# First attention's scores: two products over 128 rows become three over 64 rows, the heads of a pair alternating

**Profiler page.** One profiled execution on the slowest core, in us unless ns is written; L12 is line 12 of the kernel. 1 busy time (PEld: TensorE's weight loads), 2 busy tenths in 40 slices (PEclk: granted clock), 3 DMA queues, 4 the chain that ended last, 5 costly groups with the idle time before them and its releaser, 6 DMA issues. The chain is left out here.

```text
span 1176.9 us, 17965 instructions; the slowest of 8 cores (1167.9 to 1176.9 us)
## 1 busy us (share of the span) xinstructions
PE 1040.9 (88%) x6848; PEld 780.5 (66%) x6848; DVE 575.1 (49%) x1187; ACT 667.1 (57%) x851; POOL 343.1 (29%) x353
## 2 busy tenths in 40 slices
PE   0689999999999999971999999797999999999485
PEld 0569999999999999870799899696323232322354
DVE  5665666666666665333565554498003113040286
ACT  1365565655555555312743553154898989898231
POOL 3456555555555555212210010033000000000031
PEclk9999999999999999885899999899999999999788
DMA  7100000000000000004000000048557364430000
GB/s 211 52 11 14 10 10 10 10 11 10 10 10 11 11 5 1 1 3 110 1 1 1 1 1 1 1 139 204 121 99 98 55 95 64 63 56 8 18 1 18
DMA packets 38822, 45.82 MB, mean 39 GB/s; under 512 B 4800, under 2 KB 30400, under 8 KB 38720
## 3 DMA queue, kind: packets, MB, share of 16 engines
q1 hardware_dynamic: 38720, 44.49, 18.3%
HBM read 36.87 MB, written 7.60 MB: 38 GB/s over the span
## 5 line engine op out<-in xcount | busy, mean ns | idle before, releaser
L2104 ACT ACTIVATE probs<-scores 128x1536 f32<-128x1536 f32 x171 | 239.2, 1448 | 21.7 <-PE scores L2055 13.8
L436 PE MATMUL pf_out<-f_values,f_probs 128*128 128x65 f32 x1536 | 184.5, 274 | 0.0
L436 PEld LDWEIGHTS pf_out<-f_values,f_probs 128*128 128x128 f32 x1536 | 183.3, 194 | 0.0
L480 ACT ACTIVATE f_probs<-pf_scores 128x768 f32<-128x768 f32 (+2 forms) x136 | 105.3, 774 | 132.4 <-PE pf_scores L421 128.6
L317 POOL TENSOR_TENSOR f_probs<-f_probs,seen 128x512 f32<-128x512 f32 x128 | 146.3, 1163 | 36.8 <-ACT f_probs L480 36.6
L2071 PE MATMUL out_strips<-probs,V_all 128*32 128x512 f32 x1024 | 136.4, 605 | 0.0
L2055 PE MATMUL scores<-query_rows,key_rows 112*128 112x512 bf16 x448 | 116.6, 382 | 0.0
L2055 PEld LDWEIGHTS scores<-query_rows,key_rows 112*128 112x128 bf16 x448 | 33.2, 97 | 119.0 <-ACT probs L2104 97.2
L421 PE MATMUL pf_scores<-queries_high,f_key_parts 128*128 128x384 f32 (+2 forms) x272 | 99.5, 368 | 9.3 <-ACT f_probs L480 6.7
L2115 DVE COPY strips<-out_strips 128x512 f32<-128x512 f32 x4 | 2.8, 691 | 197.6 <-PE out_strips L2071 197.6
L421 PE MATMUL pf_scores<-queries_low,f_key_parts 128*128 128x384 f32 (+2 forms) x272 | 90.3, 334 | 0.0
(11 more groups left out here) (221 smaller groups left out, 2201.4 us busy)
## 6 DMA issues: line engine op xcount, KB each, us to landing
key_rows<-k_parts SPq DMA_DIRECT2D x96, 128.0 KB, 5.2
k_parts<-parts SPq DMA_DIRECT2D x16, 384.0 KB, 5.2
f_turns<-in_turned SPq DMA_DIRECT2D x34, 128.0 KB, 2.1
X<-in_x SPq DMA_DIRECT2D x8, 512.0 KB, 11.1
query_rows<-q_parts SPq DMA_DIRECT2D x48, 64.0 KB
ffn_weights<-in_w SPq DMA_DIRECT2D x2, 1024.0 KB, 10.6
key_rows<-in_kpos SPq DMA_DIRECT2D x16, 128.0 KB, 3.2
slope_diag<-in_sdiag SPq DMA_DIRECT2D x4, 384.0 KB
```

What stands on the lines that cost most here:

```text
L436: mm = pe.matmul(outs[:, h//4, h%4, :], probs[:, n%4, h, w%3, :], values[:, n%VALUE_SLOTS, h, :], start=b == 0, stop=b == 2, skip_group_ch ...
L480: act.activation(probs[:, n%4, 2*pair:2*pair+2, slots[0]:slots[-1]+1, :].rearrange("p h s q -> p h (s q)"), p_scores[:, :, slots[0]*P:(slo ...
L2104: act.activation(probs[:, n%4, 0:(end-first)*BANK], scores[:, n%2, 0:end-first, :].rearrange("p a b -> p (a b)"), ACT.Exp).then_inc(exps_d ...
```

**Starting point.**

| | before |
|---|---|
| time, median of 3 runs | 1180.37 us (1179.83 to 1181.52) |
| profiled execution: span of the slowest core | 1176.9 us |
| TensorE busy in it | 1040.9 us, 88% |
| weight loads (PEld) | 780.5 us, 66% |
| ScalarE busy | 667.1 us, 57% |
| VectorE busy | 575.1 us, 49% |
| GpSimd busy | 343.1 us, 29% |
| first attention, from about 36 to 520 us: score products (L421) | 544, 99.5 + 90.3 us busy |

**Task.**

```python
xn = (x - mu) * rsqrt(var + LN_EPS) * ln_g + ln_b
qk, v = split(xn @ w_qkv.T, 2)                 # keys and queries from the same qk
bq = rotate_and_scale(to_buckets(qk) * dh**-0.5)
bk = rotate_and_scale(look_around(to_buckets(qk)))
sim = einsum('bwie,bwje->bwij', bq, bk)        # masked to the 128 tokens on each side
out = einsum('bwij,bwje->bwie', softmax(sim), bv)
x = layernorm(x + out @ w_out.T)
```

**Patch.** Keys are held like the queries, high and low part in tensors of their own with head 0 of each pair on rows 0 to 63 and head 1 on rows 64 to 127. The repeat of the high queries, the zeros of the low ones and their semaphore are gone. Copies and subtractions of a position are one instruction over 128 rows instead of two over 64. The scores of a pair are six products over 64 rows instead of four over 128, and the heads alternate; each head writes its own PSUM bank, as before.

```diff
-        keys = sb("f_key_parts", [P, 3, PAIRS, 2, P], F32R)
-        queries_high = sb("queries_high", [P, PAIRS, 2, 3, P], F32R)
-        queries_low = sb("queries_low", [P, PAIRS, 2, 3, P], F32R)
+        keys_high = sb("keys_high", [P, 3, PAIRS, P], F32R)
+        keys_low = sb("keys_low", [P, 3, PAIRS, P], F32R)
+        queries_high = sb("queries_high", [P, PAIRS, 3, P], F32R)
+        queries_low = sb("queries_low", [P, PAIRS, 3, P], F32R)
...
-            pool.memset(queries_low[:, :, :, :, :].bitcast(F32), 0.0).then_inc(cleared, 1)
...
-                for head in range(2):
-                    for m, queries in enumerate((queries_high, queries_low)):
-                        mm = pe.matmul(p_scores[:, head, q], keys[:, n%3, pair, head, :],
-                                queries[:, pair, head].rearrange("p s q -> p (s q)")[:, q], start=m == 0, stop=m == 1)
+                for m, (keys, queries) in enumerate(((keys_high, queries_high), (keys_high, queries_low), (keys_low, queries_high))):
+                    for head in range(2):
+                        mm = pe.matmul(p_scores[:, head, q], keys[own(head), n%3, pair, :],
+                                queries[own(head), pair].rearrange("p s q -> p (s q)")[:, q], start=m == 0, stop=m == 2)
...
-                for head in range(2):
-                    ins = act.copy(keys[own(head), n%3, :, head, :], p_turn[own(head)])
-                ins.then_inc(keys_high_ready, 1)
+                act.copy(keys_high[:, n%3, :, :], p_turn[:, :, :]).then_inc(keys_high_ready, 1)
...
-                for head in range(2):
-                    ins = act.copy(queries_high[own(head), :, head, w%3, :], p_turn[own(head)])
-                ins.then_inc(queries_high_ready, 1)
-
-                act.wait_ge(queries_high_ready, w)
-                for head in range(2):
-                    act.copy(queries_high[other(head), :, head, w%3, :],
-                            queries_high[own(head), :, head, w%3, :].bitcast(F32)).then_inc(queries_repeated, 1)
+                act.copy(queries_high[:, :, w%3, :], p_turn[:, :, :]).then_inc(queries_high_ready, 1)
...
-                for head in range(2):
-                    ins = dve.tensor_tensor(keys[other(head), n%3, :, head, :], p_turn[own(head)],
-                            keys[own(head), n%3, :, head, :].bitcast(F32), ALU.subtract)
-                ins.then_inc(keys_low_ready, 1)
+                dve.tensor_tensor(keys_low[:, n%3, :, :], p_turn[:, :, :], keys_high[:, n%3, :, :].bitcast(F32),
+                        ALU.subtract).then_inc(keys_low_ready, 1)
...
-                for head in range(2):
-                    ins = dve.tensor_tensor(queries_low[own(head), :, head, w%3, :], p_turn[own(head)],
-                            queries_high[own(head), :, head, w%3, :].bitcast(F32), ALU.subtract)
-                ins.then_inc(queries_low_ready, 1)
+                dve.tensor_tensor(queries_low[:, :, w%3, :], p_turn[:, :, :], queries_high[:, :, w%3, :].bitcast(F32),
+                        ALU.subtract).then_inc(queries_low_ready, 1)
```

More of the change, by code:

```diff
@@ L215, in windowed_attention @@
         query_rows = sb("f_queries", [P, 2, INNER])
-        keys = sb("f_key_parts", [P, 3, PAIRS, 2, P], F32R)
-        queries_high = sb("queries_high", [P, PAIRS, 2, 3, P], F32R)
-        queries_low = sb("queries_low", [P, PAIRS, 2, 3, P], F32R)
+        keys_high = sb("keys_high", [P, 3, PAIRS, P], F32R)
+        keys_low = sb("keys_low", [P, 3, PAIRS, P], F32R)
+        queries_high = sb("queries_high", [P, PAIRS, 3, P], F32R)
+        queries_low = sb("queries_low", [P, PAIRS, 3, P], F32R)
         own = lambda head: slice(64*head, 64*head+64)
-        other = lambda head: own(1-head)
         probs = sb("f_probs", [P, 4, L0_HEADS, 3, P])
@@ L258, in windowed_attention @@
         queries_low_ready = sem("l_queries_low")
-        queries_repeated = sem("l_queries_repeated")
         scored = sem("l_scored")
@@ L411, in score @@
                     pe.wait_ge(keys_low_ready, n+1)
-                    pe.wait_ge(queries_repeated, 2*ws[-1])
+                    pe.wait_ge(queries_high_ready, ws[-1])
                     pe.wait_ge(queries_low_ready, ws[-1])
@@ L561, in keys_part @@
                 if n >= 3: dve.wait_ge(scored, 4*(n-2))
-                for head in range(2):
-                    ins = dve.tensor_tensor(keys[other(head), n%3, :, head, :], p_turn[own(head)],
-                            keys[own(head), n%3, :, head, :].bitcast(F32), ALU.subtract)
-                ins.then_inc(keys_low_ready, 1)
+                dve.tensor_tensor(keys_low[:, n%3, :, :], p_turn[:, :, :], keys_high[:, n%3, :, :].bitcast(F32),
+                        ALU.subtract).then_inc(keys_low_ready, 1)
             def queries_part(w):
                 dve.wait_ge(queries_high_ready, w)
-                if w == 1: dve.wait_ge(cleared, 2)
                 if w >= 4: dve.wait_ge(scored, 4*(w-1))
-                for head in range(2):
-                    ins = dve.tensor_tensor(queries_low[own(head), :, head, w%3, :], p_turn[own(head)],
-                            queries_high[own(head), :, head, w%3, :].bitcast(F32), ALU.subtract)
-                ins.then_inc(queries_low_ready, 1)
+                dve.tensor_tensor(queries_low[:, :, w%3, :], p_turn[:, :, :], queries_high[:, :, w%3, :].bitcast(F32),
+                        ALU.subtract).then_inc(queries_low_ready, 1)
             def out_part(w):
```

**Forecast.** The prediction took TensorE alone to bound the first attention's steady state: overlap gains against switch costs gave -2 us in the middle, and the ramp saved 4 us. About 6 us less made 1174 us, range 1155 to 1216.

**Outcome.** Change in run time: +0.51%.

The changed kernel took 1185.4 us (median), the kernel before 1179.54 us in the same comparison: ratio 1.0051, with a 95% interval from 1.0038 to 1.0064. It is slower, by some 6 us. Executions in which the four cores of a die ran at a clearly lower clock, here one of six with 1324.7 us at 0.81, are left out of all ratios. The profiled execution took 1185.02 us, its slowest core spans 1183.2 us.

A forecast was written before the change was run, and what follows sets the result against it.

The forecast's parts named there:

- TensorE alone sets the pace in the middle, so what ScalarE and VectorE save counts only in the ramp.: First attention, 300 to 400 us: TensorE busy all 100 us, ScalarE 58, VectorE 62; in the ramp TensorE busy 18.17 of 24.
- If the halves work at once, 24 products cost the time of 12, 0.7 us less.: First attention's scores, per position: 24 half-row products at 0.17 us, overlapped, take 2.1 us where 16 whole ones cost 2.8.
- serial halves: Strongest way to end slower: half-row products don't overlap, 1.4 us more a position, 33 times, less the ramp: some 1222 us.
- A switch costs 0.06 to 0.1 us, eight of them 0.5 to 0.8 us a position.: TensorE in the first attention: price of each change between divided and whole array, taken from the second attention's products.
- the prediction's own pitch of 0.23 us a product: Second attention: 0.17 us scaled to 512 columns; eight products would need 1.84 us but took 1.00, so array parts overlap.
- The milder way to end slower: First attention: a switch exposes the 0.19 us weight load, as no load is drawn ahead across it; about 1188 us.
- About 4 us saved in the ramp.: First attention's six or so ramp positions: ScalarE's repeat and half the remaining copies and subtractions go, 4 us saved.
- The sum: Whole kernel: steady state -6 to +3 us over some 33 positions, middle -2, plus 4 us saved in the ramp; 1174 us.

**Why the prediction was wrong.**

The main cause of the measured slowdown, 1179.5 to 1185.4 us (ratio 1.0051), is that TensorE enters and leaves the divided array (two halves of 64 rows) four times in each window position of the first attention, once for each pair of heads, and each time pays 0.35 us for both borders. Three products a pair over 64 rows took 14.56 us a position where three over 128 rows took 13.17, with the same count of instructions, so the division alone costs 1.39 us. The streaming time that it saves is half of that: the time of one product a pair, 0.70 us a position (13.87 us with four whole products a pair, 13.17 with three).

- "TensorE alone sets the pace in the middle, so what ScalarE and VectorE save counts only in the ramp." Half right. TensorE stayed without idle time, but the merged copies alone, beside four whole products a pair, shortened a position from 14.04 to 13.87 us: ScalarE's key copies, 1.18 us in two, had held up an exponential that TensorE waited for, 0.13 us in each position. The busy share of 100% hid it. Beside the divided products the same copies are worth nothing in the middle (14.59 us with the old ones and with the new ones), since these products start later anyway.
- "If the halves work at once, 24 products cost the time of 12, 0.7 us less." Right: pairs of products, one on each half, follow each other at 0.18 us, and putting three products on the second half beside three on the first cost 0.03 us a position. I had named serial halves as the strongest way to a slower kernel, 1222 us; that did not happen.
- "A switch costs 0.06 to 0.1 us, eight of them 0.5 to 0.8 us a position." This is the step that failed. Measured: 0.35 us for entering and leaving, 0.18 and 0.17 us in the mean of the four pairs, 1.4 us a position. I took the price from the second attention, where three whole bf16 products in front of strips took 0.75 us for 0.69, and that holds the delay of one start only. The cost sits in two starts on each side. On entering, behind the projection, the first product starts 0.08 us late, with its own weight load beside it and none ahead, and the second, whose load could not run ahead either, 0.10 us late; on leaving it is 0.08 and 0.06 us. The same rows of the second attention had a warning in them: eight strips took 1.00 us there, and the trace has them start four at a time, so that by the prediction's own pitch of 0.23 us a product two such turns would need 0.46. The half microsecond between them was left out of the price; no run shows what it is.
- The milder way to end slower that the prediction named, a border that exposes the weight load of 0.19 us, about 1188 us, is the mechanism that came true. Loads run one product ahead while the division stays as it is, and across a border none runs for 0.36 us on entering and 0.25 on leaving. Its figure of 1188, near the measured 1185.4, is in part luck: 0.19 us at each of eight borders less the 0.7 saved is 0.8 us a position, some 27 us over 33 positions, less 4 in the ramp, about 1204. Dividing the products alone did cost 0.72 us a position, near that 0.8, but the 0.17 us of the held-up exponential came off, and so did what the merged copies saved at the end of the attention, two terms that the prediction put at nothing. With the old copies left in place the divided products took 1199.7 us. The Trainium skill, "TensorEngine Tiling (Array Packing)", section "Key Properties", says that changing the tiling mode, not just the tile, drains TensorE. The late starts on both sides agree with it; the 0.35 us is what both borders cost in all, and how much of it is drain and how much exposed load the runs do not show apart.
- "About 4 us saved in the ramp." Nearly right, 5.1 us on core 2 and 5.3 in the mean of the eight, and the copies do it: with the merged copies and four whole products a pair the ramp is as short (60.4 us for 65.6 on core 2). Not foreseen was the end of the attention, 4.4 us on core 2 and 2.0 in the mean: the last query window's chain of copies had stopped TensorE for 1.9 us, and on six of eight cores the granted clock had then fallen, to 0.63 over 10 us on core 2. With the merged copies the wait is 0.4 us and the clock stays full there, though on three cores it fell later, from 516 us on.
- The sum was -2 in the middle and -4 in the ramp, 1174 us. Measured it is, in the mean of the eight cores, +14.1 in the middle (0.55 us a position), -5.3 in the ramp, -2.0 at the end and -0.3 in the rest: +6.6 us of span, +6 for the kernel. The 0.55 are +0.72 from dividing the products with the new copies in place (13.87 to 14.59) less the 0.17 that the copies had been worth; with the old copies in place the division costs 0.55 and the copies then add nothing.

As a two by two table of ratios to the kernel before: whole products with old copies 1, with new copies 0.9859; divided products with old copies 1.0150, with new copies 1.0051. The copies are the good half of this change: they bring back 1.0 of the 1.5% that the division costs with the old copies.

**What to carry to other kernels.**

Halving the rows of a product pays only if the products of one visit to the divided array save more than the two borders cost: here 0.17 us of streaming saved against 0.35 us, four times a position. To gain, by an estimate from these two numbers, a visit would have to save more than two whole stretches of 384 columns by overlap, or several visits would have to be joined into one; neither was run. And when a change joins two ideas, time each alone: the merged copies without the divided array were worth 1.4%, though ScalarE, which they spare, was only 58% busy.

**What the runs showed of the hardware.**

- The two halves take their products independently. With the program's order changed from alternating heads to one head's three and then the other's, the first and the fourth product still ran together, and a position took 14.61 us for 14.59. The Trainium skill, "TensorE: Matmul & The Clock Gate", section "Part 3: Packing small matmuls", has matmuls start in strict program order; this run shows otherwise for products on different halves, and the measurement decides.
- Entering and leaving the divided array cost 0.35 us together with fp32r weights of 128 columns, independent of whether one half or both are used (14.56 and 14.59 us a position).
- In the kernel before, a stop of TensorE of 1.9 us after some 410 us at the full clock was followed by a fall of the granted clock on six of eight cores, on core 2 to 0.63 over 10 us. On cores 4 and 7 the same stop was followed by none, and their spans were the two shortest. Where the copies were merged and the wait was 0.4 us, no core of the changed kernel lost the clock at that place, but three of them did later, from 516 us on. With three whole products a pair three cores lost it ahead of the attention's end. With three products on one half the clock fell in the ramp on all eight cores and near the end on five, with no longer wait at the end than in the changed kernel. So one execution can hold cores with and without a fall in the same instructions; what decides it stays open.
